# Own attention in two parts around the first tile, and the weight fold inside the global pass

### Which function is being tuned?

```python
h = layernorm(x) * (1 + ca) + sa                       # x: 1 x 2048 x 128
q, k, v = h @ Wq + bq, h @ Wk + bk, h @ Wv + bv
scores = where(causal, q @ k.T / sqrt(128), -1e30)
m = max(scores)                                        # ONE maximum over all 2048 x 2048
e = exp(scores - m)
x = x + ga * (e / sum(e)) @ v                          # ONE sum over all of them
h = layernorm(x) * (1 + cb) + sb
for i in range(6):                                     # windowed attention (W = 32), 16 heads of 64
    q, k, v = split(shift_tokens(h) @ Wqkv[i])
    q, k = rotary(l2norm(q) * qs[i]), rotary(l2norm(k) * ks[i])
    h = h_ + softmax(8 * q @ k.T within two windows) @ v @ Wo[i]
    h = h_ + (a * gelu(gate)) @ W2[i] + b2[i]          # a, gate = LN(shift(h)) @ W1[i] + b1[i]
x = x + gb * h
```

### What was edited?

The fold of the weights moves from behind the own attention into the global pass: after the scores of a chunk TensorE makes at most one fold, in PSUM banks 6 and 7, and ScalarE copies it out ahead of that chunk's exponential; the layers are folded in the order 2, 3, 4, 5, 0, 1, and their weights are loaded ahead of the own mask, but for those of layers 0 and 1. The chunks of the global pass are cut anew, across key tiles, into 17 of exactly 1024 columns. The own attention is done in two parts, the columns 61 to 256 (195 wide) over all 16 key tiles, and then 256 to 512 (256 wide); the LayerNorm of tiles 0 and 1 and the projections, squares, norms and rotary products of the first tile stand between the steps of the second part. The LayerNorm of tiles 2 and 3 comes after it, and their way into `xa` in the second turn of the pipeline. One value of the LayerNorm in the layers (`nl_y`) lives in PSUM instead of SBUF, and the buffers of the arena are laid out anew.

```diff
-CHUNKS = [(s, q, min(2 * BANK, T - q)) for s in range(NT) for q in range(P * s, T, 2 * BANK)]
-FOLD = [(_l, _i) for _l in range(L) for _i in range(2)]
+for _s in range(NT):
+    _q = P * _s
+    while _q < T:
+        _n = min(BANK - _c % BANK, T - _q)
+        PIECES.append((_c, _s, _q, _n))
+        _c, _q = _c + _n, _q + _n
+CHUNKS = [[x for x in PIECES if x[0] // (2 * BANK) == i] for i in range(-(-_c // (2 * BANK)))]
+FOLD = [(_l, _i) for _l in (2, 3, 4, 5, 0, 1) for _i in range(2)]
...
+        nl_y = bank(1)[:, P:P + 1]
+        PARTS = ((OWN - USED, 2 * P), (2 * P, OWN))
+        def own_bank(k, s):
+            return bank(s % 6 if not k else 1 + s % 3 if s < 8 else 1 + s % 2)
+        def free_from(s):
+            return s - 2 if s < 8 else s - 1
...
             sp.dma_start(diag, diagt).then_inc(s_masks, 16)
+            for l in range(2, L):
+                fold_weights(l)
             sp.dma_start(ownm, ownt).then_inc(s_masks, 16)
-            for l in range(4):
+            sp.wait_ge(t_xnT, 1 + NT // 4)
+            for l in range(2):
                 fold_weights(l)
...
                 if i == 0:
                     pe.wait_ge(v_v, 4)
+                while u < len(FOLD) * (i + 1) // NC:
+                    fold(u)
+                    u += 1
...
-            for u in range(2):
-                fold(u)
+            def own(values, scores):
+                for s in values:
+                    own_values(1, s)
+                    if s + 3 < NT and scores:
+                        own_scores(1, s + 3)
+            for s in range(3):
+                own_scores(1, s)
             pe.wait_ge(v_x1, 1)
-            tr(b6[:, 0:P], x1[:, 0:P]).then_inc(t_x1t, 1)
-            for t in REST:
-                last = tr(b7[:, P * (t - 1):P * t], x1[:, P * t:P * t + P])
+            for t in range(2):
+                last = tr(b6[:, P * t:P * t + P], x1[:, P * t:P * t + P])
             last.then_inc(t_x1t, 1)
-            for u in range(2, 5):
-                fold(u)
+            own(range(0, 4), True)
             pe.wait_ge(v_xn2, 1)
-            tr(b6[:, 0:P], x2n[:, 0, :]).then_inc(t_x2T, 1)
-            for u in range(5, 8):
-                fold(u)
+            tr(bank(0)[:, 0:P], x2n[:, 0, :]).then_inc(t_x2T, 1)
+            own(range(4, 5), True)
...
+            def others_by_channel():
+                pe.wait_ge(v_xn2, OT)
+                for t in range(2, OT):
+                    last = tr(bank(4)[:, P * (t - 2):P * (t - 1)], x2n[:, t, :])
+                last.then_inc(t_x2T, 1)
+                pe.wait_ge(a_xa, 3)
...
+            queries(0, 0)
+            own(range(5, 6), True)
+            keys(0, 0)
+            own(range(6, 7), True)
+            pe.wait_ge(v_xn2, 2)
+            tr(b6[:, 0:P], x2n[:, 1, :]).then_inc(t_x2T, 1)
+            pe.wait_ge(a_oe, NT + 6)
+            keys(0, 1)
+            own(range(7, 8), True)
+            queries(0, 1)
+            own(range(8, NT), True)
+            pe.wait_ge(v_x1, 2)
+            for t in range(2, OT):
+                last = tr(bank(4)[:, P * (t - 2):P * (t - 1)], x1[:, P * t:P * t + P])
+            last.then_inc(t_x1t, 1)
-            queries(0, 0)
-            fold(8)
-            keys(0, 0)
-            fold(9)
-            keys(0, 1)
...
             for n in range(1, E + 3):
...
+                if n == 2:
+                    others_by_channel()
...
+            for i, pieces in enumerate(CHUNKS):
+                while u < len(FOLD) * (i + 1) // NC:
+                    folded(u)
+                    u += 1
+                act.wait_ge(v_nm, i + 1)
+                d = chunk(i)
+                A(d, d, ACT.Exp, scale=SCALE, bias=negm[:, i:i + 1], accum_out=esum[:, i:i + 1]).then_inc(a_e, 1)
...
+            own_exponentials(1, range(0, 4))
+            before_layers(1, 0, 1, bank(0))
+            own_exponentials(1, range(4, 7))
+            query_squares(0, 0)
+            own_exponentials(1, range(7, 8))
+            key_squares(0, 0)
+            before_layers(2, 1, 2, b6)
+            own_exponentials(1, range(8, 9))
+            key_squares(0, 1)
+            own_exponentials(1, range(9, 10))
+            query_squares(0, 1)
+            own_exponentials(1, range(10, 13))
+            norm_roots(0)
+            own_exponentials(1, range(13, NT))
...
                 exponentials(n - 1, 0)
+                if n == 1:
+                    others_arrive()
...
+            own_residual(0, b7)
+            own_masked(1, range(0, 2))
+            statistics(by_token, range(0, 1))
+            own_masked(1, range(2, 3))
+            deviations(range(0, 1))
+            normalised(x2n, by_token, 0, 1, v_xn2)
+            own_masked(1, range(3, 5))
+            statistics(by_token, range(1, 2))
+            own_masked(1, range(5, 6))
+            deviations(range(1, 2))
+            normalised(x2n, by_token, 1, 2, v_xn2)
+            own_masked(1, range(6, 8))
...
             rotary_queries(0, 0)
             query_norms(0, 0)
+            own_masked(1, range(8, 9))
             key_norms(0, 0)
             rotary_keys(0, 0)
+            own_masked(1, range(9, 10))
...
+            key_norms(0, 1)
+            own_masked(1, range(10, 11))
+            query_norms(0, 1)
+            own_masked(1, range(11, 13))
+            guarded_norms(0)
+            own_masked(1, range(13, 14))
+            inverse_norms(0)
+            own_masked(1, range(14, NT))
+            rotary_queries(0, 1)
+            rotary_keys(0, 1)
+            own_residual(1, bank(4))
+            dve.wait_ge(t_x1t, 2)
+            statistics(by_token, range(2, OT))
+            deviations(range(2, OT))
+            normalised(x2n, by_token, 2, OT, v_xn2)
...
-            pool.wait_ge(t_av, NT)
-            pool.wait_ge(s_tab, 16)
-            G.memset(pr[0], 0.0)
-            scaled_tables(0)
             pool.wait_ge(t_f, len(FOLD))
             for q_ in QTz:
                 last = G.memset(q_[:, :], 0.0)
             last.then_inc(g_qz, 1)
+            G.memset(pr[0], 0.0)
+            pool.wait_ge(s_tab, 16)
+            scaled_tables(0)
```

More of the change, by code:

```diff
@@ L50 @@
 USED = OTHERS + LOOK_BACK * L
-CHUNKS = [(s, q, min(2 * BANK, T - q)) for s in range(NT) for q in range(P * s, T, 2 * BANK)]
-FOLD = [(_l, _i) for _l in range(L) for _i in range(2)]
-FOLD_BANKS = (((1, 2), (3, 4)), ((1, 2), (1, 2)))
+PIECES, _c = [], 0
+for _s in range(NT):
[6 more added lines that the diff above has]
+FOLD = [(_l, _i) for _l in (2, 3, 4, 5, 0, 1) for _i in range(2)]
 WHOLE, UPPER, LOOKBACK = range(3)
@@ L167, in program @@
         nq_x, nq_g, nq_l, nq_y, nq_a, nq_b = cols(64), cols(32), cols(32), cols(32), cols(32), cols(32)
-        nl_l, nl_y, nl_a, nl_b, rl, epsc = cols(1), cols(1), cols(1), cols(1), cols(1), cols(1)
+        nl_l, nl_a, nl_b, rl, epsc = cols(1), cols(1), cols(1), cols(1), cols(1)
         smax, rsum = cols(16), cols(16)
@@ L180, in program @@
         xtok = buf(NS * P).rearrange("p (t d) -> p t d", t=NS)
-        vtok = arena[:, OWN:OWN + T]
-        xn_at = off[0]
         xntok = buf(NS * P).rearrange("p (t d) -> p t d", t=NS)
-        Eown = [arena[:, xn_at + OWN * i:xn_at + OWN * i + USED] for i in range(4)]
         hT = buf(OWN + T)
[L186 to L192, removed]
+        qT0 = buf(T)
+        kT0, vtok, ownm, qT_own = buf(T), buf(T), buf((NT - 1) * P + OWN), buf(OWN)
+        Eown = [buf(OWN) for _ in range(4)]
+        diag, wmod_s, wq_s, wk_s, wv_s = buf(P), buf(768), buf(P), buf(P), buf(P)
+        stages = [arena[:, 0:2048], arena[:, 2048:4096], wqk[:, 2048:], KT[:, 0:2048], KT[:, 2048:4096], QTz[0][:, :]]
         wv_st, wo_st = [a[:, 0:1024] for a in stages], [a[:, 1024:2048] for a in stages]
@@ L203, in program @@
         sqq, sqk, qsn, ksn = [buf(1024)], [buf(1024)], [buf(1024)], [buf(1024)]
-        qc, kc = [buf(1024) for _ in range(2)], [buf(1024) for _ in range(2)]
-        sm, pr, pT = ([buf(1024) for _ in range(2)], [buf(1024) for _ in range(2)],
-                      [buf(1024) for _ in range(2)])
+        first = [buf(1024) for _ in range(3)]
+        kc = [first[2], buf(1024)]
+        assert off[0] <= 2 * NS * P + OWN + 2 * T
+        rest = [buf(1024) for _ in range(6)]
+        qc, pr = [first[0], rest[0]], [first[1], rest[1]]
+        sm, pT = rest[2:4], rest[4:6]
         ysb = [buf(2048) for _ in range(2)]
@@ L228, in program, with chunk, E_of @@
         hgp, hap = bank(2)[:, 0:3 * P], bank(1)[:, 0:3 * P]
+        nl_y = bank(1)[:, P:P + 1]
         FIRST_OUT = 0
         HALVES = (slice(0, 64), slice(64, P))
+        def chunk(i):
+            o = 2 * BANK * (i % 3)
+            return ps[:, o:o + sum(x[3] for x in CHUNKS[i])]
+        PARTS = ((OWN - USED, 2 * P), (2 * P, OWN))
[3 more added lines that the diff above has]
+            return s - 2 if s < 8 else s - 1
+        def E_of(k, s):
+            return Eown[s % 4][:, PARTS[k][0] - PARTS[0][0]:PARTS[k][1] - PARTS[0][0]]
         def half_of(bufs, e, h):
@@ L271, in program @@
```

(170 more changed lines are left out.)

### What did one profiled run look like?

The page is one execution under the profiler, slowest core; times in us unless marked ns, Lnnn a source line. Parts: engine busy times, 40 slices in busy tenths (PEclk is TensorE's granted clock), DMA queues, the critical chain, the costliest instruction groups (busy, mean ns, idle before and its releaser), DMA issues.

```text
span 511.4 us, 10710 instructions; the slowest of 8 cores (503.9 to 511.4 us)
## 1 busy us (share of the span) xinstructions
PE 449.9 (88%) x3482; PEld 322.7 (63%) x3482; DVE 379.8 (74%) x947; ACT 332.5 (65%) x620; POOL 231.7 (45%) x223
## 2 busy tenths in 40 slices
PE   2799899974999999689999999999999999999974
PEld 2364345643677676556776776776776776776753
DVE  4848873533768886797898898888897888878742
ACT  1446564563467778566876876866876776766754
POOL 0000000108566464656755755754756655664500
PEclk9999999987799999899999999989999999989995
DMA  6985200030000200112000220004000100000000
GB/s 164 259 267 175 99 1 1 1 123 1 0 12 3 83 1 2 20 34 84 1 1 3 45 91 3 2 1 122 13 3 1 42 2 2 1 3 1 2 2 15
DMA packets 22002, 21.56 MB, mean 42 GB/s; under 512 B 7230, under 2 KB 19132, under 8 KB 21052
## 3 DMA queue, kind: packets, MB, share of 16 engines
q1 hardware_dynamic: 21516, 20.41, 13.7%
q10 hardware_dynamic: 432, 0.46, 0.3%
HBM read 20.67 MB, written 0.20 MB: 41 GB/s over the span
## 4 chain that ended last, share of the span: by engine, by line
PE 68%; DVE 14%; ACT 7%; issue 6%; POOL 2%; DMA 1%; DVEq 0%; SPq 0%; POOLq 0%; ACTq 0%
PE ps L402 13%; PE ps L546 11%; PE ps L677 8%; PE ps L693 7%; PE ps L641 7%; PE ps L720 5%; PE ps L492 4%; PE ps L748 3%; DVE small L1231 3%; PE ps L503 2%; PE ps L521 2%; PE ps L478 2%; DVE small L1122 2%; PE ps L636 1%; DVE arena L1297 1%
## 5 line engine op out<-in xcount | busy, mean ns | idle before, releaser
L402 PE MATMUL ps<-ident,arena 128*128 128x128 f32 x511 | 83.9, 295 | 24.8 <-DVE arena L1297 9.9
L402 PEld LDWEIGHTS ps<-ident,arena 128*128 128x128 f32 x511 | 63.3, 151 | 49.8 <-issue 18.4
L693 PEld LDWEIGHTS ps<-arena,wvo 128*128 128x128 f32 x608 | 72.6, 193 | 28.5 <-ACT arena L935 20.9
L693 PE MATMUL ps<-arena,wvo 128*128 128x128 f32 (+1 forms) x608 | 75.7, 278 | 16.2 <-ACT arena L935 16.2
L546 PE MATMUL ps<-wqk,xa 128*128 128x512 f32 x156 | 77.4, 618 | 2.5 <-issue 2.5
L1420 POOL TENSOR_TENSOR arena<-arena,small 128x512 f32<-128x512 f32 x40 | 41.8, 1045 | 48.3 <-DVE small L1223 48.0
L1399 POOL TENSOR_TENSOR arena<-arena 128x512 f32<-128x512 f32 x38 | 48.4, 1274 | 28.4 <-DVE arena L1181 28.3
L1405 POOL TENSOR_TENSOR arena<-arena 128x512 f32<-128x512 f32 x40 | 50.8, 1270 | 21.9 <-DVE arena L1191 21.9
L1429 POOL TENSOR_TENSOR arena<-arena,small 128x512 f32<-128x512 f32 (+1 forms) x38 | 36.3, 956 | 43.9 <-DVE small L1265 43.5
L935 ACT ACTIVATE arena<-ps 128x1024 f32<-128x1024 f32 (+1 forms) x38 | 35.4, 930 | 18.4 <-PE ps L677 18.4
L677 PE MATMUL ps<-arena 64*128 64x256 f32 x272 | 43.0, 402 | 0.2 <-ACT arena L928 0.2
(11 more groups left out here) (138 smaller groups left out, 864.7 us busy)
## 6 DMA issues: line engine op xcount, KB each, us to landing
wqk<-in_L_ffn_Wqkv SPq DMA_DIRECT2D x6, 1024.0 KB, 6.5
w1b<-in_L_ffn_W SPq DMA_DIRECT2D x6, 341.0 KB, 3.5
arena<-const_own_mask SPq DMA_DIRECT2D x1, 1216.0 KB, 10.3
arena<-in_L_attn_x SPq DMA_DIRECT2D x4, 256.0 KB, 7.9
arena<-values_by_channel SPq DMA_DIRECT2D x2, 512.0 KB, 10.7
arena<-in_L_ffn_Wo SPq DMA_DIRECT2D x2, 512.0 KB, 12.5
KT<-values_by_channel SPq DMA_DIRECT2D x2, 512.0 KB, 6.7
KT<-in_L_ffn_Wo SPq DMA_DIRECT2D x2, 512.0 KB, 8.7
```

What stands on the lines that cost most here:

```text
L402: return nc.tensor.transpose(o, i, ident[0:n, 0:n])
L693: last = mm(op[:, c:].rearrange("p (w q) -> p w q", q=W), wvo[:, o:o + P], y4[:, c // W:, j // 2, j % 2, :], start=(h == FIRST_OUT and j = ...
```

### What were the times without the change?

| | before |
|---|---|
| median of 3 runs | 512.42 us (511.02 to 534.52) |
| profiled execution, its own time | 513.21 us |
| its span, slowest core | 511.4 us (cores 503.9 to 511.4) |
| PE, DVE, ACT, POOL busy | 449.9, 379.8, 332.5, 231.7 us |
| granted TensorE clock, slowest core | 0.963 |
| DMA read | 20.67 MB |
| global pass, by the chain of waits | 33.2 to 68.3 us |
| own attention | 68.3 to 93.7 us |
| first windowed scores | 126.1 us |

### Did it help?

New time over old: 0.973, so faster.

| | before | changed |
|---|---|---|
| median of 4 runs each | 512.52 us | 499.20 us |
| ratio, 95% interval | | 0.973 [0.969, 0.977] |
| profiled execution, its own time | 513.21 us | 500.01 us |
| its span, slowest core | 511.4 us | 498.2 us |
| its cores, median | 506.1 us | 491.0 us |

The ratios and the times given for experiments 1 and 6 leave out executions in which the cores of one die ran slower at a lower clock (the medians above keep them); beside experiments 5 and 6 the kernel before had only such ones, so these two have no ratio.

What follows compares the result with a forecast made beforehand. After the first part of the own attention VectorE was expected to bind, with the layers unchanged. The terms -2 -2 -3 gave about 505.5 us from 512.4, range 497 to 514.

Steps and rivals of the forecast that it cites:

- The layers themselves do not change: Layers after the rebuilt start: claimed unchanged, so they add nothing to the sum.
- The global pass: Pass before the own attention: twelve of 17 chunks about 2.9 us, five about 2.0; some 45 us for 35, ending near 78.5.
- its risks: Slower side, start: VectorE stalls TensorE and ScalarE, own mask after 33 us; together some 8 us more, no clock gained, 517.
- The first part of the own attention: After the global pass: 12 us plus 1 for start and end, ending near 91.8, 2 us ahead of before.
- From there to the first scores: After the first part: first tile's scores at 29 us, second tile's projections at 33, where the same stretch took 35.
- VectorE did not bind as was said: After the first part VectorE should bind: mask additions 7 us, rotary products and squares 8, LayerNorms, roots and residuals about 10.
- By the second tile: Start up to the second tile's projections: 2 us gained by the first part's end and 2 us more after it.
- The clock term: Around the first scores, granted clock 0.79 to 0.80 before: a busier TensorE should keep more of it, for 3 us.

Runs made afterwards that it cites:

- experiments 1: The kernel before with one edit, the root of the layers' LayerNorm (nl_y) in PSUM: 501.6 us, ratio 0.978 [0.974, 0.982].
- 6: The kernel before, root in SBUF, results of the correction's first and second steps (nl_a, nl_b) in PSUM: 498.9 us (497.1 to 503.0), no ratio.
- experiments 5: The kernel before, root in SBUF, result of the correction's first step (nl_a) in PSUM: 509.3 us, no ratio.
- second set of runs: The changed kernel measured again without further edits, beside other runs on the same chip: 497.50 us, ratio 0.971 [0.968, 0.974].

### Why the forecast range held and its reasons mostly did not

The forecast was 505.5 us, 7 less than before, of which 4 from the rebuilt start and 3 from the clock just behind it. Measured were 499.2 us, a ratio of 0.973 [0.969, 0.977], and 0.971 in a second set of runs. The direction and the range held the result, the range by luck in good part: what made most of the gain was not in the sum.

**Main cause, which the forecast did not have.** The step that failed is "The layers themselves do not change". The diff moved one value per partition, the root of the layers' LayerNorm, from SBUF to PSUM. Until then the second of three small VectorE steps after it had both inputs in SBUF and stood still for the rest of a GpSimd multiplication: 0.94 us in place of 0.16, in 128 of its 152 executions on the eight cores, on the chain to the next matmuls. In the other 24, with GpSimd idle, it took 0.16. That move alone, put into the kernel before, gave 501.6 us, a ratio of 0.978 [0.974, 0.982], or 11 us. By the median of the eight cores, which a low clock on the slowest one does not blur, it gave 12.5 us of 15.3 (507.6 before, 495.1 with the root alone, 492.3 changed). All of the change but that move gave 1.001 [0.999, 1.003]. The rest of the change is thus worth nothing by itself and 3 to 4 us once the root is in PSUM.

The 18 turns of the pipeline, each taken from its fastest core, sum to 327.3 us before, 318.4 changed and 317.6 with the root alone. The three steps together became 0.8 us shorter, most turns 0.5; what takes up the difference was not followed. With the root left in SBUF and the first step's result in PSUM the wait moved to the third step (0.73 us) and the kernel took 509.3 us; with both steps' results in PSUM it was gone from both, the turns summed to 317.9 and the kernel took 498.9. So it is the pair of SBUF inputs against a running GpSimd instruction, not the cell.

**The global pass.** Forecast: 45 us in place of 35 with the fold inside, done near 78.5. Measured: 44.3 us from the first maximum to the exponential that closes the pass, where the clock stayed up, done at 80.3 on the median core. TensorE was busy for 43.2 of 45 us. The size was right; 1.7 us came on top because the pass waits for the own mask, now queued behind 4 MB of weights. The forecast had that wait only among its risks. With it taken away the pass ended 3.1 us earlier in the profiled execution, but the median of the cores gained 0.8 us over all executions, within their scatter, and the timed kernel nothing (497.4 against 497.5).

**The first part of the own attention** took 10.5 us, not 13 (80.3 to 90.8): ended near 91.8 by the forecast. **From there to the first scores** 29 us were forecast, 29.7 measured. But VectorE did not bind as was said: from 92 to 116 us it was busy for 19.0 of 24 us and TensorE for 19.4, and on one core from 92 to 127 us ScalarE waited 6.7 us for VectorE's mask additions, TensorE 2.7 us for ScalarE and VectorE 2.0 us for TensorE's scores. The LayerNorm of tiles 2 and 3 met GpSimd in the same way as the layers' LayerNorm. Slowest core, 120.4 to 123 us of the timeline:

```profile
119.98 1.26 POOL L1516 TENSOR_TENSOR arena<-arena 128x512 f32<-128x512 f32 x1
...
120.42 0.86 DVE L1138 TENSOR_SCALAR small<-small 128x2 f32<-128x2 f32 x1
121.20 0.72 POOL L1502 TENSOR_TENSOR arena<-tabb,scl 128x256 f32<-128x256 f32 x1
121.31 0.65 DVE L1115 TENSOR_SCALAR small<-small 128x2 int32<-128x2 int32 x1
121.89 1.05 POOL L1531 TENSOR_TENSOR arena<-arena,small 128x512 f32<-128x512 f32 x1
121.99 0.97 DVE L1116 TENSOR_TENSOR small<-small 128x2 f32<-128x2 f32 x1
122.99 0.16 DVE L1117 SCALAR_TENSOR_TENSOR small<-small 128x2 f32<-128x2 f32 x1
```

Three steps of two values took 2.5 us, each ending with a GpSimd instruction, and their neighbours 0.16. Two of them have one tensor input. The Trainium skill, "SBUF — State Buffer", section "Who interferes with whom", counts `tensor_scalar` among the instructions that can take the port pair shared with GpSimd, where its operands allow it. The trace agrees in that both waited, 0.86 and 0.65 us; whether it is for that reason no run separates. What freeing them would bring was not tried.

**By the second tile** a gain of 4 us was forecast and 2.5 measured (the maximum over that tile's squared sums starts at 131.4 us, before at 133.9).

**The clock term failed in its form.** Forecast: 3 us from a busier TensorE after the start. Up to the second tile TensorE's clock was at the lower of its two levels (1.2 in place of 2.4 GHz) for 13.7 us on the median core before and for 6.8 changed (10.2 in the second set of runs), and one core's window from 126 to 150 us showed a granted clock of 0.96 in place of 0.80. A drop of 6.8 us, beginning at about 121 us, stayed. But the second tile came only 2.5 us earlier, less than the 4 forecast without any clock gain, so no gain from the clock shows there; that TensorE mostly waits in that stretch (busy for 3.4 of 9.6 us before) would explain it.

The clock changed in the layers instead, which the forecast did not have either. Between the second and the 20th tile it was at the lower level for 11.9 us before, 13.7 with all of the change but the root, 8.5 with the root alone and 3.4 with both. The 1.3 us that the start had won without the root were lost again there. The layers' 12.6 us are 8.9 of shorter turns and 3.7 of higher clock, the first by the sum of the fastest turns, the second as what is left. The split is rough, as the turn at 203 us has a low clock on every core and gives 1.0 of the 8.9. Why the clock falls at 391 and 449 us with the slower turns and not with the quicker ones stays open; no run isolates it.

### What carries over to other kernels?

In a diff, a buffer that changes its memory is as much a change as one that moves work: look up each instruction that reads it. In a profile, divide a group's mean by its elements: one value per partition at 898 ns beside the same form at 203 is a wait that the profile counts as busy time, and the timeline of VectorE and GpSimd side by side names its holder. And a start made shorter is not yet a shorter kernel where the clock can fall elsewhere: here a start 1.3 us shorter left the kernel at 1.001. Compare such changes turn by turn, by the fastest core of each, before crediting them. What two parts of a change are worth can also depend on the order: everything but the root gave nothing first and 3 to 4 us second.

### What did the runs show of the hardware?

- A VectorE step of one value per partition with both tensor inputs in SBUF, begun while GpSimd multiplies from SBUF, does not end before GpSimd's instruction: in the kernel before 128 of 128 such second steps ended 0.01 to 0.02 us after it (0.90 to 1.02 us in place of 0.16). With either tensor input in PSUM it took 0.15 to 0.17 us beside the same GpSimd instruction, every time.
- The wait follows what is left of GpSimd's instruction: 0.94 us for the second step, 0.73 for the third, and 0.36 to 0.39 for a first step that began 0.7 us into a multiplication of 1.05. A first step that began 0.12 us before the end of one multiplication and 0.07 us before the start of the next took 0.16 us: it was not held up by the one that began after it.
- The clock fell at nearly the same time on most cores of an execution (seven of eight at about 203, 391 and 449 us in one), and kernels with the same matmuls in the layers had from 3.4 to 13.7 us of the lower level between the second and the 20th tile.
